# P V gathered in three blocks a half instead of four, the sums behind the first of them

## The chip, the cores and the metric

One core of a Trainium2 chip runs the whole program in one launch. The metric is the device time of that launch in microseconds (us), lower is better. Times come from repeated runs of one build, and the rows further down from one execution that was recorded by the hardware profiler.

## The reference

The block has two layers, both with a residual: `x = x + attention(layernorm(x), ctx)`, then `x = x + ffn(layernorm(x))`. `x` and `ctx` are 8 x 1024 x 512 in float32. What matters here is the attention between the projections:

```python
scores = jnp.einsum('bhqd,bhkd->bhqk', q, k) / jnp.sqrt(jnp.float32(D_HEAD))
attn = jax.nn.softmax(scores, axis=-1)
out = jnp.einsum('bhqk,bhkd->bhqd', attn, v)
```

There are 16 heads of 32 dimensions, 1024 queries and 1024 keys in each of 8 batches.

## The kernel before

Three stages follow each other: `project` makes q, k and v, `attend` does the attention, `finish` does the output projection and the feed-forward layer. Only `attend` is touched. It works on groups of four heads (`HG` = 4); there are 32 groups, and each is done in two *halves* of 512 queries, so that 64 halves (`NH`) run one after the other, all written out. Every engine has its own instruction stream, and the streams meet in semaphores.

A half has 32 *units* (`U`): eight chunks of 128 keys (`KC`) by four heads, head fastest. The order on TensorE is written by hand (lines 770 to 785):

- `unit(n, u)`, line 709: the scores of one chunk and one head, keys on the partitions, into one of three PSUM banks `score` (`RING` = 3). The queries carry the negated row maxima as two extra rows, so the exponential can follow at once. ScalarE takes it from there (line 827) and writes `prob[kc]`. A unit waits until the score three places back has been read.
- `fill(e)`, line 743: the scores of a *later* half (14 fills ahead), queries on the partitions, into one of four PSUM banks `m_bank` (`MRING` = 4). VectorE takes the maximum of each (`take`, line 841). A fill waits until the bank of four fills back is free. There are 33 fills a half, one per unit and two behind unit 31; one of the 33 turns the 16 collected columns of maxima with a transpose (line 758), VectorE splits the result in two (lines 846 and 848), and SP sends it into the two extra rows of the queries (`set_maxima`, line 630).
- `gather(n, step)`, line 718: P V for the chunks of one block, four heads side by side in strips of 32 columns of the array, accumulated in the one bank `out_bank`. With `BLOCKS` = 4 a block has two chunks (`CHUNKS`), eight units (`PER`). A block is gathered `GATHER_AT` = 4 units after its last unit: behind units 11, 19 and 27, and the last block behind unit 3 of the next half.
- `make_sums(n - 1)`, line 732: the softmax sums of the half before. GpSimd has added up chunks 0 to 5 (line 800, `ADDED` = 6) into `acc`; three matmul groups with a block of ones sum `acc`, chunk 6 and chunk 7 over the partitions into a `score` bank. They stand behind the gather after unit 19 (`BEFORE_SUMS` = 20), and ScalarE copies them out ahead of its unit 20 (`take_sums`, line 811).

ScalarE waits at each new chunk until the gather of the half before has read that chunk's `prob` (line 823), and for GpSimd's addition of it. `take_raw` (line 805) copies `out_bank` out behind unit 3. VectorE, besides the maxima, negates the collected maxima once a half (line 853) and inverts older sums once a half (line 860), six fills into the half. SP issues all transfers in order, per half: keys and queries of a later group, v, the raw output, the inverses, the maxima, the sums.

Of the kernel before, what the change touches and what calls it, by code (L numbers as in the profile page):

```python
# [18 lines left out]
HG = P // DH  # L19
G = H // HG  # L20
QT = L // P
KC = L // P
# [31 lines left out]
def tile_of_scores(nc, bank, q_stack, k_stack, t, k):  # L54
    h, qt, j = k // (TT * NB), k // NB % TT, k % NB
    return nc.tensor.matmul(bank[:], q_stack[0:STACK, t % 2, h, qt * P:(qt + 1) * P],  # L56
                            k_stack[0:STACK, h, j * BLK:(j + 1) * BLK], start=True, stop=True)
# [466 lines left out]
def attend(nc, q_half, k_half, v_rows, mask_rows, inverse_rows, ident, attended, weights, nat, loaded, q_first, k_first,  # L524
# [11 lines left out]
    with ExitStack() as ctx:  # L536
# [3 lines left out]
        def sem(name):  # L540
            return ctx.enter_context(nc.semaphore("b_" + name))

        U = KC * HG
        RING = 3
        MRING = 4
        BLOCKS = 4
        PER = U // BLOCKS
        CHUNKS = KC // BLOCKS
        GATHER_AT = 4
        BEFORE_SUMS = U - 16 + GATHER_AT  # L550
        ADDED = 6
        A = HG * (ADDED - 1)
        RAW_AT = GATHER_AT - 1
# [28 lines left out]
        read_out = sem("read_out")  # L582
        gathered = sem("gathered")
# [17 lines left out]
        def place(n, u):  # L601

            return n * U + max(n - 1, 0) + u + (n > 0 and u >= BEFORE_SUMS)

        def sums_place(n):
            return place(n + 1, BEFORE_SUMS) - 1 if n + 1 < NH else place(n, U - 1) + 1

# [4 lines left out]
        def made(e):  # L612
            return e + 1 - FIRST

        def fills_at(n, u):
            span = begin[n + 1] - begin[n]
            return range(begin[n] + u * span // U, begin[n] + (u + 1) * span // U)

        @block.sync
        def _(sp):  # L620
            def load_q(g, j):
                load_queries(sp, q_stack[g % 2], q_half, g, j, q_loaded[g % 2][j])
# [4 lines left out]
            def load_v(g):  # L627
                sp.dma_start(v_in[g % 2][:], v_rows[g]).then_inc(v_loaded[g % 2], 16)
# [34 lines left out]
            def half(n):  # L663
                g = n // 2
                if n > 0:
# [3 lines left out]
                    if n % 2 == 0 and g + 1 < NG:  # L669
                        for h in range(HG):  # L670
                            load_k(g + 1, h)
                        load_q(g + 1, 1)
                        sp.wait_ge(gathered, n * BLOCKS)
                        load_v(g + 1)
# [32 lines left out]
        @block.tensor  # L707
        def _(pe):
            def unit(n, u):
                p, h, kc = n // 2 % 2, u % HG, u // HG  # L710
                if u == 0 and n > 0:
                    pe.wait_ge(max_set, n * 32)
                if place(n, u) >= RING:
                    pe.wait_ge(read_out, place(n, u) - (RING - 1))
                nc.tensor.matmul(score[place(n, u) % RING][:], k_stack[p][0:STACK + 2, h, kc * P:(kc + 1) * P],  # L715
                                 q_stack[p][0:STACK + 2, n % 2, h, :], start=True, stop=True).then_inc(scored, 1)

            def gather(n, step):
                p = n // 2 % 2
                if step == 0:  # L720
                    pe.wait_ge(v_loaded[p], n // 4 * 16 + 16)
                    if n > 0:
                        pe.wait_ge(raw_made, n)
                pe.wait_ge(read_out, place(n, (step + 1) * PER - 1) + 1)
                for kc in range(CHUNKS * step, CHUNKS * (step + 1)):
                    for h in range(HG):
                        last = nc.tensor.matmul(out_bank[h * DH:(h + 1) * DH, :], v_in[p][:, kc, h * DH:(h + 1) * DH],  # L727
                                                prob[kc][:, h, :], tile_position=(0, h * DH),
                                                start=kc == 0, stop=kc == KC - 1)
                last.then_inc(gathered, 1)  # L730

            def make_sums(n):
                bank = score[sums_place(n) % RING]
                pe.wait_ge(pool_added, (n + 1) * A)
                pe.wait_ge(read_out, sums_place(n) - (RING - 1))
                parts = [acc[n % 2]] + prob[ADDED:]
                for k, part in enumerate(parts):
                    for h in range(HG):
                        last = nc.tensor.matmul(bank[h * DH:(h + 1) * DH, :], ones_block[:], part[:, h, :],
                                                start=k == 0, stop=k == len(parts) - 1, tile_position=(0, h * DH))  # L740
                last.then_inc(scored, 1)

            def fill(e):
                kind, t, k = fills[e]
                bank, p = m_bank[e % MRING], t // 2 % 2
                if e - FIRST >= MRING:
                    pe.wait_ge(m_free, made(e) - MRING)
                if kind == "tile":
                    if k == 0 and t == 2:
                        pe.wait_ge(ones_set, 32)  # L750
                    if k == 0 and t > 1:
                        pe.wait_ge(q_loaded[p][t % 2], (t // 4 + p) * 48)
                    if k % (TT * NB) == 0 and t % 2 == 0:
                        pe.wait_ge(k_loaded[p][k // (TT * NB)], (t // 4 + p) * 64)
                    last = tile_of_scores(nc, bank, q_stack[p], k_stack[p], t, k)
                else:
                    pe.wait_ge(neg_made, t)
                    last = nc.tensor.transpose(bank[0:COLS, 0:P], neg_max[:], ident[:])
                last.then_inc(m_filled, 1)

            def turn_wo(c):
                if c == 0:
                    pe.wait_ge(loaded[0], 16)
                    pe.wait_ge(m_free, made(len(fills) - 1))
                for o in range(C):
                    last = nc.tensor.transpose(m_bank[c][:, o * P:(o + 1) * P], nat[0][:, o, c * P:(c + 1) * P], ident[:])
                last.then_inc(wo_turned, 1)

            pe.wait_ge(block_made, 1)
            for n in range(NH):  # L770
                for u in range(U):
                    unit(n, u)
                    for e in fills_at(n, u):
                        fill(e)
                    if u % PER == GATHER_AT - 1:
                        if u >= PER:
                            gather(n, u // PER - 1)
                        elif n > 0:
                            gather(n - 1, BLOCKS - 1)
                    if u == BEFORE_SUMS - 1 and n > 0:  # L780
                        make_sums(n - 1)
                    if n == NH - 1 and u in WO_BEHIND:
                        turn_wo(WO_BEHIND.index(u))
            gather(NH - 1, BLOCKS - 1)
            make_sums(NH - 1)

# [16 lines left out]
        @block.scalar  # L803
        def _(act):
            def take_raw(n):
                act.wait_ge(gathered, n * BLOCKS + BLOCKS)
                if n > 1:
                    act.wait_ge(stored[n % 2], n // 2 * 16)
                nc.scalar.activation(raw[n % 2][:], out_bank[:], ACT.Copy).then_inc(raw_made, 1)

            def take_sums(n):
                act.wait_ge(scored, sums_place(n) + 1)
                if n > 0:
                    act.wait_ge(sums_moved, n * 64)
                nc.scalar.activation(sums[:], score[sums_place(n) % RING][:], ACT.Copy).then_inc(read_out, 1)

            for n in range(NH):
                for u in range(U):
                    h, kc = u % HG, u // HG
                    if u == BEFORE_SUMS and n > 0:  # L820
                        take_sums(n - 1)
                    if h == 0 and n > 0:
                        act.wait_ge(gathered, (n - 1) * BLOCKS + kc // CHUNKS + 1)
                        if kc < ADDED:
                            act.wait_ge(pool_added, (n - 1) * A + HG * max(kc, 1))
                    act.wait_ge(scored, place(n, u) + 1)
                    nc.scalar.activation(prob[kc][:, h, :], score[place(n, u) % RING][:], ACT.Exp).then_inc(read_out, 1)  # L827
                    if u == RAW_AT and n > 0:
                        take_raw(n - 1)
            take_raw(NH - 1)  # L830
            take_sums(NH - 1)
# [531 lines left out]
```

## Time and profile before

| | us |
|---|---|
| median of 3 runs | 3091.47 (3091.46 to 3092.13) |
| profiled execution | 3090.01 |
| its span, first to last instruction | 3088.2 |
| TensorE busy | 3027.3 (98%) |
| VectorE busy | 2181.1 (71%) |
| GpSimd busy | 1775.7 (57%) |
| ScalarE busy | 1546.7 (50%) |

PE is TensorE, PEld its weight loads, which overlap with its matmuls, DVE is VectorE, ACT is ScalarE, POOL is GpSimd, SPq the transfers that SP issues. "L715" is line 715 of the kernel. Busy shares are averages over the three stages, so the stage that the change touches is read in a half of its own. In rows of a timeline the numbers in front are the start and the length; "x8" says that eight like instructions stand merged in a row; in brackets stands the time that the engine had nothing running just before, and what ended it. "issue" means that nothing that the profile shows ended it.

### The profile page before, as it was taken

What the parts mean: (1) busy time and instruction counts of PE and PEld (TensorE: products, weight loads), DVE (VectorE), ACT (ScalarE), POOL (GpSimd) and SP (SyncE); (2) the same over time, 40 slices, a digit from 0 to 9 for tenths busy, and PEclk for the clock granted to TensorE, in tenths of its full rate; (3) what the DMA queues carried; (4) which work ended last, traced back from release to release, by engine and by line L of the source; (5) the groups of instructions that cost most, each with busy time, mean ns of one, the idle gap of its engine ahead of it and who ended that gap; (6) DMA issues with size and microseconds to landing.
All of it is one profiled execution on the core that took longest, in us unless ns stands there. A gap on an engine that the chain in (4) does not pass through costs nothing. (4 is left out here: it accounts for less than half of the span.)

```text
span 3088.2 us, 46782 instructions
## 1 busy us (share of the span) xinstructions
PE 3027.3 (98%) x16048; PEld 2001.0 (65%) x16048; DVE 2181.1 (71%) x3809; ACT 1546.7 (50%) x2886; POOL 1775.7 (57%) x1353
## 2 busy tenths in 40 slices
PE   8999999999999999999999999999987999999999
PEld 6888888755555555555555555555535888888887
DVE  5444445677777777777777777777746877877876
ACT  3222222156666666666666666666653433443442
POOL 0000001089999999999999999999971222222120
PEclk9999999989999999999999999999997999999999
DMA  6655555452323233232323232323213223223221
GB/s 223 215 190 211 196 197 204 160 149 71 98 71 94 74 87 81 76 92 73 92 70 94 68 95 71 98 71 98 61 40 109 69 94 109 78 85 109 89 74 55
DMA packets 209886, 331.15 MB, mean 107 GB/s; under 512 B 40058, under 2 KB 74898, under 8 KB 209714
## 3 DMA queue, kind: packets, MB, share of 16 engines
q1 hardware_dynamic: 209716, 329.01, 35.1%
q8 instruction: 91, 1.49, 0.2%
q14 instruction: 79, 0.65, 0.1%
HBM read 209.20 MB, written 118.10 MB: 106 GB/s over the span
## 5 line engine op out<-in xcount | busy, mean ns | idle before, releaser
L841 DVE TENSOR_REDUCE part_max<-b_m 128x1 f32<-128x512 f32 x2002 | 1231.7, 677 | 384.4 <-PE b_m L56 384.4
L800 POOL TENSOR_TENSOR b_acc<-b_acc,b_prob 128x512 f32<-128x512 f32 x1024 | 1275.3, 1290 | 0.0
L827 ACT ACTIVATE b_prob<-b_score 128x512 f32<-128x512 f32 x2048 | 1037.7, 625 | 260.8 <-PE b_score L715 144.4
L727 PE MATMUL b_out<-b_prob,b_v_in 128*32 128x512 f32 x4096 | 496.3, 602 | 1.0 <-ACT b_prob L827 1.0
L715 PE MATMUL b_score<-q_first,k_first 99*128 99x512 f32 x1024 | 422.8, 417 | 3.6 <-DMA q_first<-max_half 2.4
L715 PE MATMUL b_score<-b_q_stack,b_k_stack 99*128 99x512 f32 x1024 | 422.0, 418 | 4.4 <-DMA b_q_stack<-max_half 3.6
L56 PE MATMUL b_m<-b_k_stack,b_q_stack 97*128 97x512 f32 x1024 | 405.0, 401 | 0.0
L56 PE MATMUL b_m<-k_first,q_first 97*128 97x512 f32 x978 | 387.9, 402 | 0.0
L800 POOL TENSOR_TENSOR b_acc<-b_prob 128x512 f32<-128x512 f32 x256 | 320.7, 1288 | 90.5 <-ACT b_prob L827 90.5
L715 PEld LDWEIGHTS b_score<-b_q_stack,b_k_stack 99*128 99x128 f32 x1024 | 192.6, 189 | 184.5 <-issue 105.8
L715 PEld LDWEIGHTS b_score<-q_first,k_first 99*128 99x128 f32 x1024 | 194.2, 190 | 179.2 <-issue 106.6
L357 POOL TENSOR_TENSOR a_rstd<-a_variance,a_power 128x4 f32<-128x4 f32 x14 | 14.2, 1011 | 454.2 <-DVE a_variance L425 454.2
L727 PEld LDWEIGHTS b_out<-b_prob,b_v_in 128*32 128x32 f32 x4096 | 107.4, 109 | 240.9 <-issue 177.5
L56 PEld LDWEIGHTS b_m<-b_k_stack,b_q_stack 97*128 97x128 f32 x1024 | 194.9, 190 | 39.7 <-DVE part_max L841 15.2
L1037 POOL TENSOR_TENSOR pair<-whole,pair 128x2048 fp32r<-128x2048 f32 x15 | 73.3, 4888 | 241.5 <-ACT pair L1122 241.5
L56 PEld LDWEIGHTS b_m<-k_first,q_first 97*128 97x128 f32 x978 | 186.4, 191 | 37.6 <-DVE part_max L841 14.4
L79 PE MATMUL c_a<-c_xk,c_w 128*128 128x512 f32 x768 | 181.2, 396 | 12.7 <-ACT c_act_sq L1145 7.0
L79 PE MATMUL c_v<-q_first,pair 128*128 128x512 f32 x768 | 179.9, 393 | 6.8 <-DVEq L1171 6.8
L79 PE MATMUL a_p<-a_xT,a_w 128*128 128x512 f32 x768 | 184.5, 394 | 0.0
L79 PE MATMUL a_p<-a_w,a_cT 128*128 128x512 f32 x768 | 184.2, 393 | 0.0
L79 PE MATMUL a_p<-a_cT,a_w 128*128 128x512 f32 x768 | 179.3, 390 | 0.0
L79 PE MATMUL c_v<-c_w,c_kact 128*128 128x512 f32 x768 | 178.4, 391 | 0.0
(123 smaller groups left out, 3358.6 us busy)
## 6 DMA issues: line engine op xcount, KB each, us to landing
q_half<-a_q_out SPq DMA_DIRECT2D x32, 1024.0 KB, 6.1
k_half<-pair SPq DMA_DIRECT2D x32, 1024.0 KB, 5.4
q_first<-q_half SPq DMA_DIRECT2D x96, 256.0 KB, 4.6
k_first<-k_half SPq DMA_DIRECT2D x192, 128.0 KB
b_q_stack<-q_half SPq DMA_DIRECT2D x96, 256.0 KB, 4.5
b_k_stack<-k_half SPq DMA_DIRECT2D x192, 128.0 KB
a_x_in<-in_x_dram SPq DMA_DIRECT2D x16, 1024.0 KB, 7.5
a_c_in<-in_ctx_dram SPq DMA_DIRECT2D x16, 1024.0 KB, 5.5
```

What stands on the lines that cost most here:

```text
L56: return nc.tensor.matmul(bank[:], q_stack[0:STACK, t % 2, h, qt * P:(qt + 1) * P], k_stack[0:STACK, h, j * BLK:(j + 1) * BLK], start=True ...
L79: last = nc.tensor.matmul(out, stat(s, c), mov(m, c), start=n == 0, stop=n == 3 * C - 1)
L357: nc.gpsimd.tensor_tensor(rstd[:], variance[:], power[:], ALU.pow).then_inc(rstd_made, 1)
L715: nc.tensor.matmul(score[place(n, u) % RING][:], k_stack[p][0:STACK + 2, h, kc * P:(kc + 1) * P], q_stack[p][0:STACK + 2, n % 2, h, :], st ...
L727: last = nc.tensor.matmul(out_bank[h * DH:(h + 1) * DH, :], v_in[p][:, kc, h * DH:(h + 1) * DH], prob[kc][:, h, :], tile_position=(0, h * DH),
L800: nc.gpsimd.tensor_tensor(total[:, h, :], prob[0][:, h, :] if kc == 1 else total[:, h, :], prob[kc][:, h, :], ALU.add).then_inc(pool_added, 1)
L827: nc.scalar.activation(prob[kc][:, h, :], score[place(n, u) % RING][:], ACT.Exp).then_inc(read_out, 1)
L841: nc.vector.tensor_reduce(part_max[t % 2][:, col, j:j + 1], bank[:], mybir.AxisListType.X, ALU.max).then_inc(m_free, 1)
L1037: nc.gpsimd.tensor_tensor(a_half[1][:], a_in[:], a_half[0][:].bitcast(F32), ALU.subtract).then_inc(a_low, 1)
```

## The change

The eight chunks of a half are gathered in three blocks instead of four: chunks 0 to 2, 3 to 5, and 6 and 7. A block is still gathered four units after its last unit, which is behind units 15 and 27 and, for the last one, behind unit 3 of the next half. The sums of the half before stand behind the first of these gathers, that is behind unit 15 instead of unit 19, and ScalarE copies them out ahead of unit 16. ScalarE's wait for `gathered` follows the new blocks. Units, fills, their order, the matmuls of a chunk and everything on the other engines' streams stay.

```diff
-        BLOCKS = 4
-        PER = U // BLOCKS
-        CHUNKS = KC // BLOCKS
+        BOUNDS = [0, 3, 6, KC]
+        BLOCKS = len(BOUNDS) - 1
+        BLOCK_OF = [step for step in range(BLOCKS) for kc in range(BOUNDS[step], BOUNDS[step + 1])]
         GATHER_AT = 4
-        BEFORE_SUMS = U - 16 + GATHER_AT
+        BEHIND = [BOUNDS[step + 1] * HG + GATHER_AT - 1 for step in range(BLOCKS)]
+        BEFORE_SUMS = BEHIND[0] + 1
...
-                pe.wait_ge(read_out, place(n, (step + 1) * PER - 1) + 1)
-                for kc in range(CHUNKS * step, CHUNKS * (step + 1)):
+                pe.wait_ge(read_out, place(n, BOUNDS[step + 1] * HG - 1) + 1)
+                for kc in range(BOUNDS[step], BOUNDS[step + 1]):
...
-                    if u % PER == GATHER_AT - 1:
-                        if u >= PER:
-                            gather(n, u // PER - 1)
-                        elif n > 0:
-                            gather(n - 1, BLOCKS - 1)
+                    if u in BEHIND:
+                        gather(n, BEHIND.index(u))
+                    if u + U in BEHIND and n > 0:
+                        gather(n - 1, BLOCKS - 1)
...
-                        act.wait_ge(gathered, (n - 1) * BLOCKS + kc // CHUNKS + 1)
+                        act.wait_ge(gathered, (n - 1) * BLOCKS + BLOCK_OF[kc] + 1)
```

## Rows read from the trace of the kernel before

**Rows 1.** The page's totals: busy us, share of the span, instructions.
```profile
span 3088.2 us, 46782 instructions
PE 3027.3 (98%) x16048; PEld 2001.0 (65%) x16048; DVE 2181.1 (71%) x3809; ACT 1546.7 (50%) x2886; POOL 1775.7 (57%) x1353
```

**Rows 2.** Window of one half: length, busy us of PE, PEld, DVE, ACT, POOL, clock, DMA.
```profile
1322.37:1348.51 26.14, 26.14 (x157) 13.92 (x153) 20.15 (x36) 17.18 (x34) 24.92 (x21) 1.00 0.17 43
```

**Rows 3.** Waits from 700 to 2300 us: total us, times, longest us.
```profile
DVE part_max L841 <- PE b_m L56: 363.5, 246, 4.7
...
PEld b_score L715 <- issue: 203.9, 243, 1.0
...
PEld b_m L56 <- DVE part_max L841: 29.1, 118, 0.3
```

**Rows 4.** Timeline of the weight loads, one half: start us, length us.
```profile
1328.13 0.19 PEld L715 LDWEIGHTS b_score<-b_q_stack,b_k_stack 99*128 99x128 f32 x1 [0.84 <-issue]
...
1331.43 0.19 PEld L56 LDWEIGHTS b_m<-k_first,q_first 97*128 97x128 f32 x1 [0.16 <-DVE part_max L841]
...
1332.03 0.19 PEld L56 LDWEIGHTS b_m<-k_first,q_first 97*128 97x128 f32 x1 [0.29 <-DVE part_max L841]
1332.45 0.16 PEld L727 LDWEIGHTS b_out<-b_prob,b_v_in 128*32 128x32 f32 x8 [0.24 <-ACT b_prob L827]
...
1334.31 0.19 PEld L715 LDWEIGHTS b_score<-b_q_stack,b_k_stack 99*128 99x128 f32 x1 [0.84 <-issue]
...
1337.55 0.19 PEld L715 LDWEIGHTS b_score<-b_q_stack,b_k_stack 99*128 99x128 f32 x1
1337.72 0.19 PEld L56 LDWEIGHTS b_m<-k_first,q_first 97*128 97x128 f32 x1
1338.28 0.16 PEld L727 LDWEIGHTS b_out<-b_prob,b_v_in 128*32 128x32 f32 x8 [0.37 <-issue]
...
1340.14 0.19 PEld L715 LDWEIGHTS b_score<-b_q_stack,b_k_stack 99*128 99x128 f32 x1 [0.84 <-issue]
...
1344.08 0.16 PEld L727 LDWEIGHTS b_out<-b_prob,b_v_in 128*32 128x32 f32 x8 [0.36 <-ACT b_prob L827]
...
1348.51 0.19 PEld L715 LDWEIGHTS b_score<-b_q_stack,b_k_stack 99*128 99x128 f32 x1 [0.84 <-issue]
...
1352.41 0.16 PEld L727 LDWEIGHTS b_out<-b_prob,b_v_in 128*32 128x32 f32 x8 [0.37 <-ACT b_prob L827]
```

**Rows 5.** Timeline of VectorE in the same stretch.
```profile
1328.90 5.47 DVE L841 TENSOR_REDUCE part_max<-b_m 128x1 f32<-128x512 f32 x9 [0.97 <-PE b_m L56]
1335.08 1.89 DVE L841 TENSOR_REDUCE part_max<-b_m 128x1 f32<-128x512 f32 x3 [0.71 <-PE b_m L56]
1336.88 0.24 DVE L860 RECIPROCAL b_inverse<-b_sums_in 128x16 f32<-128x16 f32 x1
1337.04 3.01 DVE L841 TENSOR_REDUCE part_max<-b_m 128x1 f32<-128x512 f32 x5
...
1345.10 0.17 DVE L853 TENSOR_REDUCE neg_max<-part_max 128x16 f32<-128x32 f32 x1
...
1349.29 1.88 DVE L841 TENSOR_REDUCE part_max<-b_m 128x1 f32<-128x512 f32 x3 [3.41 <-PE b_m L56]
1351.09 0.27 DVE L846 CAST max_half<-b_m 16x128 fp32r<-16x128 f32 x1
...
1351.60 2.46 DVE L841 TENSOR_REDUCE part_max<-b_m 128x1 f32<-128x512 f32 x4
```

**Rows 6.** Timeline of ScalarE: eight exponentials of one run.
```profile
1334.94 4.02 ACT L827 ACTIVATE b_prob<-b_score 128x512 f32<-128x512 f32 x8
```

**Rows 7.** Timeline of GpSimd: the first additions of a half.
```profile
1335.67 5.01 POOL L800 TENSOR_TENSOR b_acc<-b_prob 128x512 f32<-128x512 f32 x4 [1.22 <-ACT b_prob L827]
```

**Rows 8.** SP's issue of the maxima (timeline), and their size and landing (DMA issues).
```profile
1325.56 1.18 SPq L633 DMA_DIRECT2D b_q_stack<-max_half  x2
...
b_q_stack<-max_half SPq DMA_DIRECT2D x64, 8.0 KB, 1.8
```

## The prediction

> **What bounds the kernel now.** I read the page's totals first [rows 1]: TensorE is busy for 3027.3 of 3088.2 us, and no other engine passes 71%. Then the windows by stage [rows 2]: in one half of the attention loop (26.14 us) TensorE is busy throughout at a granted clock of 1.00 (the 2.4 GHz level), VectorE for 20.15 us, GpSimd for 24.92 us. So the path runs along TensorE's own instruction stream; GpSimd is next, with 1.2 us to spare. Busy time does not say whether TensorE is held up inside its stream, so the waits of the loop come next [rows 3]: 243 stops of 0.84 us before a score's weight load that no other engine ends, 118 waits of TensorE for a `b_m` bank (VectorE frees them), 29.1 us in all, and 246 waits of VectorE for `b_m`, 363.5 us.
>
> The weight-load timeline of one half [rows 4] shows how these hang together. I call the units and fills between two gathers a *run* and what lies between two runs a *stop*. R is the time of a run's first score load. The half beginning at 1328.13 is run 4.32, stop 1.86, run 3.97, stop 1.86, run 3.94, stop with sums 4.43, run 3.90, stop 1.86 (its end is not shown; three of the four gather stops are equal): 26.14 in all, the period of [rows 2]. Only the first run, with nine fills (unit 31 carries two), has waits for VectorE: its eighth fill loads 3.30 us and its ninth 3.90 us after R, each marked as released by `part_max`. The other three runs have eight fills and none. VectorE is the slower partner within a run but starves at each stop [rows 5]: one reduction per 0.60 us ((5.47 - 1.89)/6), against 0.46 us per unit and fill on TensorE ((1337.55 - 1334.31)/7, [rows 4]), then 0.71 to 3.41 us idle.
>
> **The change part by part.**
>
> *Gathers.* The eight chunks per half stay; one stop goes, and the stops become 2 chunks, 3 chunks with the sums, 3 chunks. Sums are three parts of the same matmul form as a chunk, so a chunk costs (4.43 - 1.86)/3 = 0.86 us and a stop's fixed part is 1.86 - 2 x 0.86 = 0.14 [rows 4]. After: 1.86 + (1.86 + 0.86 + 2.57 = 5.29) + 2.72 = 9.87 us, before 3 x 1.86 + 4.43 = 10.01. The saving is 0.14 us a half.
>
> *Runs.* The nine-fill run (units 28 to 3) stays at 4.32. The other 24 units go from three runs of eight (3.97 + 3.94 + 3.90 = 11.81) to two of twelve. Without VectorE, the eighth fill loads 3.41 after R (1337.72 - 1334.31), four more follow at between 0.46 and ScalarE's pitch of 0.49 ((4.02 - 0.60)/7, some 0.60 taken for one by itself, [rows 6]; three score banks make it the limit late in a run), and the gather starts 0.56 later (1338.28 - 1337.72): 5.81 to 5.93 a run, 11.62 to 11.86 for two. So this part alone is worth 0.19 gained to 0.05 lost; with the stops 0.09 to 0.33 gained.
>
> *The wait that grows.* There are four `b_m` banks (`MRING`), so fill k waits until reduction k-4 is done. VectorE's first reduction in a run starts 0.77 after R (1328.90 - 1328.13, 1335.08 - 1334.31, [rows 4, 5]), the eighth therefore at 0.77 + 7 x 0.60 = 4.97. In the nine-fill run a waiting fill loads 0.73 after the start of the reduction that it waits for (3.30 - 2.57, 3.90 - 3.17). The twelfth fill then loads at 5.70, not at 5.25 to 5.37. In the run of units 4 to 15 VectorE also inverts, behind its third reduction, which shifts the rest by 0.16 (1337.04 against 1336.88, where the next reduction was due, [rows 5]): 5.86. In the run of units 16 to 27 it negates the maxima (0.17 busy, at most that much added) and takes the turned maxima in 0.51 in place of a reduction's 0.60 [rows 5]: about 5.70 again. Queued behind a waiting fill on TensorE is the gather; its loads follow a waiting fill by 0.42 (1332.45 - 1332.03). The runs are 6.28 and 6.12, together 12.40 for 11.81: 0.59 lost. Net of the stops 0.45 lost a half.
>
> *The same from VectorE's side.* A stop that finds four full banks leaves it 0.71 idle for 1.86 us [rows 5]. By that, the new stops leave 0.71, 0.71 + 0.86 = 1.57 and 0.71 + 3.43 = 4.14, in sum 6.42, where the half has 26.14 - 20.15 = 5.99 now [rows 2]; one reduction's unoverlapped end (0.08, of 0.68) goes with the stop. That gives 0.35 lost. I take 0.42 between the two.
>
> The Trainium skill, Perfetto Trace Analysis (section Optimization Strategy), says that the same gap repeated on the engine that should be saturated can mean too few buffers for the next tile. The two waits per half for a `b_m` bank agree with it; it speaks against making the runs longer.
>
> *Bounds.* If the gather follows a waiting fill by 0.56, as it follows one that did not wait, 0.28 a half is added: 0.73 lost. If VectorE's extra steps cost nothing and a bank comes free with the end of its reduction (0.69 = 1.89 - 2 x 0.60, for 0.73), both runs are 5.66 + 0.42, and 0.21 is lost.
>
> *What costs nothing.* The sums move from unit 20 to 16: GpSimd's additions of a half begin 1.36 after the R of the run of units 4 on (1335.67 - 1334.31, [rows 4, 7]) and last 24.92 us [rows 2], so they end about when the next such run begins, and the sums come 8.9 us after that (6.28 + 3 x 0.86); without that cover each us that they end late would be a us of every half. `sums` is copied out on SP's queue behind the maxima, as now. The turned maxima are done 5.5 after R (0.77 + 7 x 0.60 + 0.51), not 3.1 (1351.60 - 1348.51), but the run ends at 6.12 instead of 3.90 and the stop behind it takes 2.72 instead of 1.86; with some 2.0 us of units 28 to 31 they have 5.3 us until unit 0, where 4.7 are enough now, for two small transfers of 1.18 us to issue and 1.8 to land [rows 8]. ScalarE's waits for `gathered` concern blocks gathered half a half earlier. GpSimd's slack grows with the half.
>
> **Sum.** The half is full in 61 of 64 cases: the first has no sums to take, the last two run out of fills; a few tenths each are within the range. 61 x 0.42 = 25.6 us. The profiled execution took 3090.0 us in all (span 3088.2), so 3115.6; the median of the runs shown is 1.5 above it: 3117. The bounds are 61 x 0.21 = 13 and 61 x 0.73 = 45, from the median 3104 to 3136.
>
> **Rivals.**
>
> *VectorE keeps up.* If four banks carry it through twelve fills, only the gain of 0.09 to 0.33 is left: 5 to 20 us, 3071 to 3086, middle 3079. For it: three of four runs show no wait for VectorE; their eighth fill, at 3.41, comes after its bank is free, at 3.30. Against: a ninth fill, at some 3.9, would be just at the limit (3.90), and the difference in pitch adds up beyond it. It would take a reduction every 0.55 us or a first reduction 0.3 earlier. Chance 0.08.
>
> A rule beside it: the Trainium skill, TensorEngine Tiling (Array Packing), section Key Properties, says that changing the tiling mode drains TensorE. Fewer switches between full-array scores and 32-column gathers would gain by it, and the trace agrees that a switch costs (the 0.84 us stops); by rows one switch is not more than the 0.33 above.
>
> *They cancel.* The twelfth fill waits half as long as worked out and the switch saves its most: within 0.2% (6 us, about what a measurement of this kernel can tell from no change), 3086 to 3098. Chance 0.06.
>
> *Late maxima.* If the two transfers of the maxima landed after unit 0 of the next half was due, each half would wait there for the excess. It decides from 2.3 us later than worked out (5.3 less 1.18 and 1.8); one us beyond that gives 61 us more, 3178. Nothing in the waits shows that now. Chance 0.03.
>
> *The change does not do as it says.* The stop list is 15, 27 and 35, that is unit 3 of the next half, and the sums stand behind unit 15; I see no branch that drops a chunk. Chance 0.01, time unchanged.
>
> **How the numbers follow.** Forecast 0.82: 3104 to 3136, most likely 3117. The rivals, 0.18 in all, lie outside these ends, so that this is the range. Faster by over 0.2%: 0.08 (VectorE keeps up). Within 0.2%: 0.06 + 0.01. Slower: 0.82 + 0.03.
>
> **What would show it.** Right: three 0.84 us resumptions a half, a half of about 26.55 us, waits of TensorE for `part_max` in all three runs (six to nine a half, 1.2 to 1.4 us instead of 0.48), runs of about 6.3, 6.1 and 4.3 us, stops of 1.86, 5.29 and 2.72, VectorE idle 1.5 and 4.1 us behind the long ones. Wrong: runs of 5.9 us without such waits, a chunk that costs other than 0.86 us, or a wait at unit 0 for the maxima.

## The result and the profile after

| | us | ratio to before, 95% interval |
|---|---|---|
| before, median | 3091.47 | |
| after, median (3115.30 to 3116.59) | 3115.79 | 1.0083 [1.0070, 1.0095] |
| forecast | 3117 (3104 to 3136) | |

The change makes the kernel slower by 24.3 us. The page's totals answer to [rows 1]; the instruction counts are the same, TensorE's busy time is 24.6 us longer and the span 25.8 us:

```profile
span 3114.0 us, 46782 instructions
PE 3051.9 (98%) x16048; PEld 2011.5 (65%) x16048; DVE 2180.0 (70%) x3809; ACT 1540.1 (49%) x2886; POOL 1775.7 (57%) x1353
```

One half, between the resumptions behind two stops with sums, as in [rows 2]: 26.53 us instead of 26.14. VectorE and GpSimd have the same work as before.

```profile
1330.50:1357.03 26.53, 26.53 (x157) 14.04 (x153) 20.07 (x36) 17.08 (x34) 24.89 (x21) 1.00 0.17 42
```

0.39 us by 61 halves are 23.8 us, nearly the whole loss of 24.3. The waits of the loop, from 700 to 2300 us as in [rows 3] (total us, times, longest us):

```profile
DVE part_max L841 <- PE b_m L56: 393.4, 187, 5.3
...
PEld b_score L716 <- issue: 151.7, 181, 0.8
...
PEld b_m L56 <- DVE part_max L841: 104.9, 409, 0.3
...
PEld b_score L716 <- ACT b_prob L827: 20.0, 83, 0.5
PEld b_m L56 <- DVE max_half L848: 11.5, 57, 0.2
```

The stops of 0.84 us are 181 instead of 243, three a half. The waits of TensorE for a bank that VectorE holds rise from 118 (29.1 us) to 409 and 57 (116.4 us); at two a half before, 118 waits are 59 halves, so this is 7.9 waits and 2.0 us a half. The weight loads of one half, as in [rows 4]:

```profile
1345.53 0.19 PEld L716 LDWEIGHTS b_score<-b_q_stack,b_k_stack 99*128 99x128 f32 x1 [0.84 <-issue]
...
1350.13 0.19 PEld L56 LDWEIGHTS b_m<-k_first,q_first 97*128 97x128 f32 x1 [0.20 <-DVE part_max L841]
...
1350.72 0.19 PEld L56 LDWEIGHTS b_m<-k_first,q_first 97*128 97x128 f32 x1 [0.30 <-DVE part_max L841]
...
1351.32 0.19 PEld L56 LDWEIGHTS b_m<-k_first,q_first 97*128 97x128 f32 x1 [0.30 <-DVE part_max L841]
1351.74 0.16 PEld L728 LDWEIGHTS b_out<-b_prob,b_v_in 128*32 128x32 f32 x8 [0.24 <-issue]
...
1357.03 0.19 PEld L716 LDWEIGHTS b_score<-b_q_stack,b_k_stack 99*128 99x128 f32 x1 [0.84 <-issue]
...
1362.72 0.19 PEld L56 LDWEIGHTS b_m<-k_first,q_first 97*128 97x128 f32 x1 [0.20 <-DVE max_half L848]
1363.15 0.16 PEld L728 LDWEIGHTS b_out<-b_prob,b_v_in 128*32 128x32 f32 x8 [0.24 <-ACT b_prob L827]
...
1365.86 0.19 PEld L716 LDWEIGHTS b_score<-b_q_stack,b_k_stack 99*128 99x128 f32 x1 [0.84 <-issue]
...
1370.19 0.16 PEld L728 LDWEIGHTS b_out<-b_prob,b_v_in 128*32 128x32 f32 x8 [0.24 <-ACT b_prob L827]
...
1372.05 0.19 PEld L716 LDWEIGHTS b_score<-q_first,k_first 99*128 99x128 f32 x1 [0.84 <-issue]
```

Read from resumption to gather and from gather to resumption: run 6.21, stop with sums 5.29, run 6.12, stop 2.71, run with nine fills 4.33, stop 1.86. The last three fills of the run of units 4 to 15 wait for VectorE, 0.60 us apart, which is its pitch. VectorE in the same stretch, as in [rows 5]:

```profile
1346.29 1.89 DVE L841 TENSOR_REDUCE part_max<-b_m 128x1 f32<-128x512 f32 x3 [0.71 <-PE b_m L56]
1348.10 0.24 DVE L860 RECIPROCAL b_inverse<-b_sums_in 128x16 f32<-128x16 f32 x1
1348.26 5.40 DVE L841 TENSOR_REDUCE part_max<-b_m 128x1 f32<-128x512 f32 x9
1357.80 1.89 DVE L841 TENSOR_REDUCE part_max<-b_m 128x1 f32<-128x512 f32 x3 [4.14 <-PE b_m L56]
...
1366.63 5.47 DVE L841 TENSOR_REDUCE part_max<-b_m 128x1 f32<-128x512 f32 x9 [1.57 <-PE b_m L56]
1372.81 1.89 DVE L841 TENSOR_REDUCE part_max<-b_m 128x1 f32<-128x512 f32 x3 [0.71 <-PE b_m L56]
```

It works without a gap for all twelve reductions and then idles 4.14 and 1.57 us behind the longer stops, 0.71 behind the short one: 6.42 us a half. By the windows its time without work is 6.46 us (26.53 - 20.07), for 5.99 before ([rows 2]).

### The profile page after: what moved, and what is told of

Same layout as the page of the kernel before. It is cut to its first block and busy times, and to the rows that moved or that the text cites. A ratio compares the mean times of both kernels' runs of the same rounds, so it can differ in the third digit from the quotient of the medians.

```text
span 3114.0 us, 46782 instructions
## 1 busy us (share of the span) xinstructions
PE 3051.9 (98%) x16048; PEld 2011.5 (65%) x16048; DVE 2180.0 (70%) x3809; ACT 1540.1 (49%) x2886; POOL 1775.7 (57%) x1353
## 5 line engine op out<-in xcount | busy, mean ns | idle before, releaser
L728 PE MATMUL b_out<-b_prob,b_v_in 128*32 128x512 f32 x4096 | 482.0, 600 | 1.0 <-ACT b_prob L827 1.0
L56 PE MATMUL b_m<-b_k_stack,b_q_stack 97*128 97x512 f32 x1024 | 424.4, 420 | 0.0
L56 PE MATMUL b_m<-k_first,q_first 97*128 97x512 f32 x978 | 405.4, 419 | 0.0
L728 PEld LDWEIGHTS b_out<-b_prob,b_v_in 128*32 128x32 f32 x4096 | 113.8, 109 | 241.4 <-issue 208.8
L815 ACT ACTIVATE b_sums<-b_score 128x512 f32<-128x512 f32 x64 | 38.3, 598 | 320.5 <-PE b_score L740 320.5
```

## The experiments

The theory: in a long run each fill waits until VectorE has emptied the bank of four fills back, and the run takes VectorE's pace. Its rivals: the long stops or the new place of the sums cost the time; or the banks hold nothing up that another wait would not.

**Two blocks of four chunks.** Still fewer stops, still longer runs, and the sums stand where the kernel before has them.

```diff
-        BOUNDS = [0, 3, 6, KC]
+        BOUNDS = [0, 4, KC]
```

> Two blocks of four chunks, stops behind units 19 (with the sums, at the unit where the kernel before has them) and 3: runs of 16 and of 17 fills. By the theory (each fill waits until the reduction four back is done, one reduction per 0.60 us from 0.77 after a run's start) the runs are 0.77 + 11 x 0.60 + 0.73 + 0.16 + 0.42 = 8.7 and 0.77 + 12 x 0.60 + 0.73 + 0.42 = 9.1 us, the stops 3.6 and 6.1: 27.5 a half, 1.4 more than before, 3165 to 3190 us. If a removed stop is a gain and something else cost the time, two stops less give 3051 to 3080. If the place of the sums behind unit 15 was the cost, about 3091, as before.

Measured: 3168.29 us, 1.0247 [1.0232, 1.0263]. Its weight loads:

```profile
1304.36 0.19 PEld L716 LDWEIGHTS b_score<-q_first,k_first 99*128 99x128 f32 x1 [0.84 <-issue]
...
1313.38 0.16 PEld L728 LDWEIGHTS b_out<-b_prob,b_v_in 128*32 128x32 f32 x8 [0.24 <-ACT b_prob L827]
...
1316.95 0.19 PEld L716 LDWEIGHTS b_score<-q_first,k_first 99*128 99x128 f32 x1 [0.84 <-issue]
...
1325.56 0.16 PEld L728 LDWEIGHTS b_out<-b_prob,b_v_in 128*32 128x32 f32 x8 [0.25 <-issue]
...
1331.71 0.19 PEld L716 LDWEIGHTS b_score<-q_first,k_first 99*128 99x128 f32 x1 [0.84 <-issue]
```

Runs of 9.02 (17 fills) and 8.61 (16), where 9.1 and 8.7 were expected, and stops of 3.57 and 6.15: 27.35 a half, 1.21 more than before. TensorE's waits for a bank are 754 now (222.2 us). The loss follows the length of the runs (0, 24, 77 us for four, three, two blocks), and the place of the sums is not what makes it, for here it is the old one.

**The sums moved alone.** Four blocks, the sums one stop earlier.

```diff
-        BEFORE_SUMS = U - 16 + GATHER_AT
+        BEFORE_SUMS = PER + GATHER_AT
```

> The kernel before with four blocks, only the sums moved: behind the gather after unit 11 instead of 19, one stop earlier than before, as the changed kernel has them behind its first gather. By the theory the stop lengths only change places and the run of units 12 to 19 takes over the late start of ScalarE: within 3 us of 3091. If the early sums are what costs (a wait for GpSimd's additions, which end near the start of the run of units 4 on), 0.4 a half, 3115.

Measured: 3091.77 us, 1.0001 [0.9992, 1.0010]. Moving the sums one stop ahead costs nothing that can be measured. The stop with the sums is 4.43 us long as before, so GpSimd's additions are in time for it.

**Reductions of half the width, on both kernels.** Each reduction reads the first 256 of the 512 columns, so half of the maxima is left out and a bank comes free sooner.

```diff
-                    nc.vector.tensor_reduce(part_max[t % 2][:, col, j:j + 1], bank[:], mybir.AxisListType.X, ALU.max
+                    nc.vector.tensor_reduce(part_max[t % 2][:, col, j:j + 1], bank[:, 0:BLK // 2], mybir.AxisListType.X, ALU.max
```

On the changed kernel:

> The changed kernel with each of VectorE's reductions over the first 256 of the 512 columns (half of the maxima is left out), so that a bank of fills comes free sooner and no fill should wait. By the theory the twelve-unit runs fall from 6.21 and 6.13 to ScalarE's or TensorE's pace, 5.8 to 5.93, the nine-fill run from 4.33 to some 4.2, and the half from 26.53 to about 25.8: 3066 to 3078 us, and 5 to 20 us under the same edit on the kernel before. If the long stops or the place of the sums cost the time, the two stay about 24 us apart as they are, this one above.

On the kernel before:

> The kernel before with the same half-width reductions (half of the maxima is left out). By the theory only the run with nine fills gains, 0.14 to 0.3 a half: 3073 to 3083 us. If VectorE's waits were hidden anyway: 3091.

Measured: changed kernel 3068.20 us, 0.9924 [0.9910, 0.9937]; kernel before 3083.76 us, 0.9974 [0.9965, 0.9984], just above the range expected for it. The order of the two is reversed: with the banks free the three blocks are 15.6 us *faster* than the four. The changed kernel with this edit has no wait of a fill for VectorE from 700 to 2300 us. Its weight loads:

```profile
1310.49 0.19 PEld L716 LDWEIGHTS b_score<-b_q_stack,b_k_stack 99*128 99x128 f32 x1 [0.84 <-issue]
...
1316.35 0.16 PEld L728 LDWEIGHTS b_out<-b_prob,b_v_in 128*32 128x32 f32 x8 [0.36 <-ACT b_prob L827]
...
1319.06 0.19 PEld L716 LDWEIGHTS b_score<-b_q_stack,b_k_stack 99*128 99x128 f32 x1 [0.84 <-issue]
...
1323.24 0.16 PEld L728 LDWEIGHTS b_out<-b_prob,b_v_in 128*32 128x32 f32 x8 [0.36 <-ACT b_prob L827]
...
1325.09 0.19 PEld L716 LDWEIGHTS b_score<-b_q_stack,b_k_stack 99*128 99x128 f32 x1 [0.84 <-issue]
...
1330.95 0.16 PEld L728 LDWEIGHTS b_out<-b_prob,b_v_in 128*32 128x32 f32 x8 [0.37 <-issue]
...
1336.23 0.19 PEld L716 LDWEIGHTS b_score<-b_q_stack,b_k_stack 99*128 99x128 f32 x1 [0.84 <-issue]
```

Runs of 5.86, 4.18 and 5.86; the stops are unchanged (2.71, 1.85, 5.28). The half is 25.74 us. So the long stops and the sums are not the cost, the banks are, and the removed stop is worth 15.6 us / 61 = 0.26 us a half once they are free. Of this, 0.14 is the shorter sum of the stops; most of the rest is in the runs, for two of 5.86 take about 0.1 less than the three eight-fill runs of the kernel before with the same edit (3.96, 3.97 and 3.89).

**The inversion moved behind the last reduction of its run.** One step of 0.16 us taken out of the chain that holds the twelfth fill; nothing else changes.

```diff
-        INVERT = 6
+        INVERT = 15
```

> The changed kernel with one step of VectorE moved: the inversion of the sums stands behind the last of the twelve reductions of its run instead of behind the third, where VectorE idles anyway. By the theory its 0.16 us leaves the chain that holds the twelfth fill: the run of units 4 to 15 falls from 6.21 to about 6.05, 10 us in all, 3106. If VectorE does not set the run's length: 3116, unchanged.

Measured: 3109.83 us, 1.0057 [1.0044, 1.0071], 6.0 us less than the changed kernel. Its weight loads in the run of units 4 to 15, and VectorE:

```profile
1316.12 0.19 PEld L716 LDWEIGHTS b_score<-b_q_stack,b_k_stack 99*128 99x128 f32 x1 [0.84 <-issue]
...
1321.82 0.19 PEld L56 LDWEIGHTS b_m<-b_k_stack,b_q_stack 97*128 97x128 f32 x1 [0.30 <-DVE part_max L841]
1322.25 0.16 PEld L728 LDWEIGHTS b_out<-b_prob,b_v_in 128*32 128x32 f32 x8 [0.24 <-issue]
```

```profile
1316.89 7.26 DVE L841 TENSOR_REDUCE part_max<-b_m 128x1 f32<-128x512 f32 x12 [0.72 <-PE b_m L56]
1324.08 0.24 DVE L860 RECIPROCAL b_inverse<-b_sums_in 128x16 f32<-128x16 f32 x1
```

The twelfth fill loads 5.70 us after R, with the inversion ahead of it 5.79 (1351.32 - 1345.53). The step was worth 0.09 in that chain, not 0.16: the direction holds, the size of this term does not. [rows 5] had shown it: the five reductions behind the inversion take 3.01 us there, where 4 x 0.60 + 0.68 = 3.08 would be due, so 0.07 of the 0.16 comes back at once.

**The first fill ahead of the first score.** If VectorE's start sets the run, starting it earlier should shorten it. The condition is for the changed kernel; the same was done on the kernel before, behind its four stops.

```diff
-                    unit(n, u)
-                    for e in fills_at(n, u):
+                    ahead = fills_at(n, u)
+                    if u - 1 in BEHIND or u - 1 + U in BEHIND:
+                        for e in ahead[:1]:
+                            fill(e)
+                        ahead = ahead[1:]
+                    unit(n, u)
+                    for e in ahead:
                         fill(e)
```

On the changed kernel:

> The changed kernel, but behind each stop the first fill stands ahead of the first score instead of behind it. Nothing is added or left out. By the theory VectorE's first reduction of each run, and with it every fill that waits, comes about 0.3 us earlier: runs of 5.9, 5.8 and 4.0 to 4.2 for 6.21, 6.13 and 4.33, 0.7 to 0.9 less a half, 3061 to 3073 us, under the kernel before. If the banks are not what holds the long runs, no gain, and ScalarE starts up to 0.25 later in each run: 3115 to 3160.

On the kernel before:

> The kernel before with the first fill behind each stop ahead of the first score. By the theory only the run with nine fills gains, 0.15 to 0.3 a half: 3073 to 3083 us. The rival (banks hold nothing): 3091 or, with ScalarE 0.25 later in each of four runs, up to 3150.

Measured: changed kernel 3102.01 us, 1.0032 [1.0021, 1.0043], 13.8 less than without the edit, where 43 to 55 less were expected; kernel before 3120.50 us, 1.0093 [1.0079, 1.0107], 29 us *slower*, the rival's side. On the kernel before, a run of eight units with the edit, and TensorE's waits for ScalarE from 700 to 2300 us:

```profile
1320.45 0.19 PEld L56 LDWEIGHTS b_m<-b_k_stack,b_q_stack 97*128 97x128 f32 x1 [0.84 <-DVE part_max L846]
...
1324.57 0.16 PEld L727 LDWEIGHTS b_out<-b_prob,b_v_in 128*32 128x32 f32 x8 [0.36 <-issue]
```

```profile
PEld b_score L715 <- ACT b_prob L832: 208.8, 964, 0.6
```

The same waits in the kernel before, without the edit:

```profile
PEld b_score L715 <- ACT b_prob L827: 56.1, 277, 0.8
```

ScalarE with the edit, in that run:

```profile
1321.31 4.03 ACT L832 ACTIVATE b_prob<-b_score 128x512 f32<-128x512 f32 x8
```

ScalarE's first exponential starts 0.86 after the run's first load instead of 0.63 (1334.94 - 1334.31 in [rows 4, 6]), and the run is 4.12 long instead of 3.97. TensorE's waits for ScalarE rise from 277 (56.1 us) to 964 (208.8 us). So the theory was one engine short: a run is held by two followers, VectorE with four banks and ScalarE with three. In the kernel before, the eight-fill run of [rows 4] ends at ScalarE's pace already: its last four score loads come 0.49 apart (1336.08, 1336.57, 1337.06 and 1337.55). There is little slack in these runs: a start of ScalarE that is 0.23 us later made each of the three 0.15 to 0.22 longer.

On the changed kernel the run of units 4 to 15 falls only from 6.21 to 6.08, and here both followers are at work:

```profile
1339.60 0.19 PEld L56 LDWEIGHTS b_m<-k_first,q_first 97*128 97x128 f32 x1 [0.84 <-DVE part_max L846]
...
1341.09 0.19 PEld L716 LDWEIGHTS b_score<-b_q_stack,b_k_stack 99*128 99x128 f32 x1 [0.27 <-ACT b_prob L832]
...
1345.26 0.19 PEld L56 LDWEIGHTS b_m<-k_first,q_first 97*128 97x128 f32 x1
1345.68 0.16 PEld L728 LDWEIGHTS b_out<-b_prob,b_v_in 128*32 128x32 f32 x8 [0.24 <-issue]
```

```profile
1340.13 1.99 DVE L846 TENSOR_REDUCE part_max<-b_m 128x1 f32<-128x512 f32 x3 [0.53 <-PE b_m L56]
...
1342.20 5.40 DVE L846 TENSOR_REDUCE part_max<-b_m 128x1 f32<-128x512 f32 x9
```

VectorE's first reduction comes 0.23 earlier (0.53 after the first load for 0.76), but only the first fill was moved; the second loads 0.57 after it, as without the edit, and the fourth reduction starts 2.60 after for 2.73. The chain of reductions gained 0.13, and so did the twelfth fill (5.66 for 5.79) and the run, so VectorE accounts for the end of this one. ScalarE would end it at about the same time: nine of its score loads wait for ScalarE, whose first exponential starts 0.22 later (0.85 after the first load for 0.63), and 5.86, the run with VectorE out of the way, and 0.22 are 6.08 too. The run of units 16 to 27 falls by 0.03 only, to 6.09 in the mean; its fills show no wait for VectorE any more, and nine of its score loads wait for ScalarE.

**The same only in the run with nine fills**, on the kernel before: the one run there that VectorE holds. The edit is the last one with another condition:

```diff
+                    if u == U - PER + GATHER_AT:
```

> The kernel before, with the first fill ahead of the first score only behind the stop at unit 27, that is in the run with nine fills. The run of the fourfold edit showed 4.24 for 4.32 there and 0.15 to 0.22 lost in each of the eight-fill runs; so this one is 0.08 a half faster than before, 3086. If the loss in the other runs came from the order itself and not from ScalarE's pace, some 3100.

Measured: 3087.97 us, 0.9987 [0.9978, 0.9997], 3.9 us less than the kernel before beside it (3091.87). That run is 4.24 us now:

```profile
1326.70 0.19 PEld L56 LDWEIGHTS b_m<-k_first,q_first 97*128 97x128 f32 x1 [0.84 <-DVE part_max L846]
...
1330.94 0.16 PEld L727 LDWEIGHTS b_out<-b_prob,b_v_in 128*32 128x32 f32 x8 [0.28 <-issue]
```

The difference is small, though the interval leaves out 1, and this is the fastest of the versions that compute everything.

## Why the prediction was right or wrong

The forecast of 3117 us was for the measured reason: 3115.79, the loss all in the loop, by the wait that was named. By its own steps:

- *Gathers*: stops of 1.86, 5.29 and 2.71 us, against 1.86, 5.29 and 2.72. A chunk costs 0.86 in any block, and the saving of 0.14 a half is real.
- *The wait that grows*: the long runs were put at 6.28 and 6.12 and are 6.21 and 6.12 (6.13 one half before). The mis-sized term is the inversion: 0.16 was charged, 0.09 arrived at the twelfth fill, as the run without it shows. Net of the stops that made 0.45 a half; with 0.07 less for the inversion it is 0.38, and 0.39 was measured.
- *The same from VectorE's side*: idle times of 0.71, 1.57 and 4.14 as worked out, 6.42 in sum. It gave 0.35 lost, because 6.42, a sum of rows, was set against 5.99, which is a window's and also holds the shorter gaps; the window after has 6.46, and that gives the 0.39. So the two ways erred to opposite sides, by 0.06 and 0.04, and that the value taken between them, 0.42, is within 0.03 (2 us in all) is in part luck.
- *VectorE keeps up* was worked out as 0.09 to 0.33 gained a half. The pair of half-width reductions brought 0.26 when VectorE was made to keep up, so the rival's price was right and its condition, a reduction fast enough, was not met.
- *Late maxima*: no wait of unit 0 for the maxima's transfers is among the waits from 700 to 2300 us. *What costs nothing*: the early sums cost nothing by themselves.
- What would show it: the step that failed is the sum of TensorE's waits for banks. It was to be 1.2 to 1.4 us a half and is 116.4 / 59 = 2.0, at 7.9 waits a half, which was inside the six to nine. The waits for VectorE in part take the place of waits for ScalarE. With the half-width reductions the changed kernel has none for VectorE and 91.1 us for ScalarE, as it stands 116.4 and 20.0: 45.3 more in sum, and the time is 47.6 us longer. A sum of one engine's waits is more than what they cost.
- ScalarE's part was in the prediction only as the upper end of an unheld run (5.93 with a pitch of 0.49; 5.86 was measured with half-width reductions). That the eight-fill runs already end at that pace was not seen. The experiment with the first fill ahead missed by that on the kernel before; on the changed kernel it missed by that and by VectorE's chain, which gained 0.13 and not 0.3.

The rule of the Trainium skill on repeated gaps and too few buffers (Perfetto Trace Analysis, section Optimization Strategy) pointed to the right place: two such waits a half before, 7.9 after. The Trainium skill also says that a change of the tiling mode drains TensorE (TensorEngine Tiling (Array Packing), section Key Properties); no run here shows a drain by itself. The prediction read the 0.84 us stops before a score's weight load as the price of a switch, and they are not: they lie between weight loads, while by the matmul rows of the kernel before the gather still runs, until the next score begins:

```profile
1332.46 1.92 PE L727 MATMUL b_out<-b_prob,b_v_in 128*32 128x512 f32 x16
1334.31 0.50 PE L715 MATMUL b_score<-b_q_stack,b_k_stack 99*128 99x512 f32 x1
```

What a stop costs beyond its chunks is the 0.14; the rest of the 0.26 that a removed stop gives back lies mostly in the runs.

## What to carry to other kernels

Where an engine feeds followers that are slower than itself through a few buffers, the stops in which it does something else are when the followers catch up. Removing one saves its fixed cost and one start of a run, here 0.14 and about 0.1 us, but lets the followers' backlog grow in the longer run between; count the buffers and the two pitches, and see at which item the run would start to wait (here the ninth or tenth fill, the eighth where one unit carries two) before making it longer. Check every follower this way, since an order that favours one can take the same time from the next.

## What was not expected of the hardware

VectorE's reduction over half the columns takes 425 ns (median) where the full one takes 678: by an estimate from these two, a fixed part of some 0.17 us (2 x 425 - 678) is in each, if the rest grows with the columns. And exchanging the first score and the first fill behind each of the four stops, with the same instructions and the same waits in the program, moved ScalarE's first exponential of a run by 0.23 us and the whole kernel by 29 us.
